# Combine weights of four of eight experts carried through DRAM instead of a matrix product

## The chip, the cores and the metric

The kernel runs on one core of a Trainium2 chip. The metric is the device time of one execution in microseconds (us), as the median of several runs. Five engines work side by side, each through its own list of instructions in order: TensorE (PE in the profile, its weight loads PEld), VectorE (DVE), ScalarE (ACT), GpSimd (POOL) and SyncE (SP), which only issues DMAs. They meet through semaphores.

## The reference, cut to what matters

All of it is float32: x and the context are (16, 128, 256), with 8 experts of inner width 128.

```python
x = x + xattn(ctx, ctx, layernorm(x), ssm_kernel, D, 8)   # a causal convolution per head, weighed by q
h0 = layernorm(x)
logits = h0 @ w_gate                          # 8 experts
topk_w, topk_idx = top_k(softmax(logits), 2)
topk_w = softmax(topk_w)
combine = sum(one_hot(topk_idx, 8) * topk_w[..., None], axis=1)
out = 0
for e in range(8):
    h = gelu(h0 @ W1[e] + b1[e])
    out = out + combine[:, e:e + 1] * (h @ W2[e] + b2[e])
x = x + out
```

## The kernel before, in words

The 16 batches are worked in G = 4 groups of GB = 4, which makes TOK = 512 rows (tokens) to a group. A group passes through two halves. In the first, the attention: for each of eight steps of two heads, GpSimd (`pairs`, L1021) and ScalarE (`square`) make products of the context, TensorE convolves them by a Toeplitz matrix (`convolve`, L307 and L308), VectorE multiplies by q (`times_q`, L747 and L754) and folds (`fold`, L764), and GpSimd folds to the end (`folds`, L1028 and L1034). Then `attention_T` transposes the result and `residual` (L784) adds it to x. In the second, the experts: `norm2` (statistics L717, small steps `mo`), `rstd_2` on GpSimd (a power, L1002), `normed` on ScalarE (L556), `normed_T` on TensorE (L385), the router, and for each expert `up` (TensorE), `gelu` (ScalarE, L577), `weigh` (VectorE, L869), `high` (ScalarE, L583) and `low` (GpSimd L1039 for experts 0 to 3, VectorE L875 for 4 to 7). The last two split the weighed value into two parts for TensorE, and `down` multiplies them with W2.

The halves of neighbouring groups are interleaved by an order written out by hand. Each engine has a function `iteration(t, nxt)`, in which it finishes the experts 2 to 7 of group n = t - 1, the attention of group t, and begins the attention of group t + 1. Iterations 1 and 2 are a loop; iteration 3 has no next group; `last_group` finishes group 3 alone.

The combine weights lie with tokens on the partitions. `combine_T` transposes them, and `combine` on ScalarE (L588) copies the result to `cT`: the weights of 8 experts in 8 rows, and what rounding leaves of them in 8 others. The product `spread(n, e)` (L338) with a matrix of zeros and ones, `pickr`, sets the weights of expert e of all 512 tokens on every partition, in the PSUM buffer `ob_ps[e % 2]`. `weigh` then multiplies `hg` (the gelu) from SBUF by `ob_ps` from PSUM into the ring `hw` of RING = 4 slots, so expert e + 4 takes the slot of expert e when `high` and `low` of expert e have read it. The buffers `ob_ps` also take two of the four results of `down`.

On SP's one queue `next_k(g)` issues two loads of the next context and `store(n)` four stores, in the order of the program; each waits for its semaphores there.

Of the kernel before, what the change touches and what calls it, by code (L numbers as in the profile page):

```python
# [20 lines left out]
E, I = 8, 128  # L21
P = 128
GB = 4
# [13 lines left out]
WARM = 24  # L37
CHUNKS = 4
QR = P // 4
EPS = 1e-5  # L40


def block_kernel(nc, x, k_src, toep_src, d_src, wgate, w1, b1t, w2, b2, out):
# [7 lines left out]
    with ctx:  # L51
# [67 lines left out]
        oh2w = sb("oh2w", [P, GB, E])  # L119
        comb = sb("comb", [P, GB, E])  # L120
        combh = sb("combh", [P, GB, E], F32R)
        comb2 = sb("comb2", [P, GB, 4, P // 4])
        cT = sb("cT", [P, TOK], F32R)

# [6 lines left out]
        w1_raw = hw[:].rearrange("p r (e i) -> p (r e) i", i=I).rearrange("p (c e) i -> p c e i", c=NC)  # L131
        w2_raw = hg[:].rearrange("p r (e l) -> p (r e) l", l=L)

        y_ps = [pb(f"y_ps{i}") for i in range(2)]
# [64 lines left out]
        gelu_ok = sem("gelu_ok")  # L199
        cb_ok = sem("cb_ok")  # L200
        hw_ok = sem("hw_ok")
        hh_ok = sem("hh_ok")
# [24 lines left out]
        def _(sp):  # L227
# [6 lines left out]
            def next_k(g):  # L234

                for i in range(2):
                    sp.wait_ge(kv_ok, g * STEPS + (i + 1) * (STEPS // 2))
                    sp.wait_ge(square_ok, g * STEPS + (i + 1) * (STEPS // 2))
                    load_k(g + 1, i)

            def store(n):

                for t in range(GB):
                    sp.wait_ge(out_ok, n * GB + t + 1)
                    sp.dma_start(out[batches(n, t, 1)].rearrange("b p l -> p b l"),
                                 x_sb[:, batches(n, t, 1), :]).then_inc(stored, 16)
# [18 lines left out]
            next_k(0)  # L265
            with nc.sync.Fori(1, G - 1) as g:
                next_k(g)
                store(g - 1)
            store(G - 2)
            store(G - 1)  # L270
# [6 lines left out]
        def _(pe):  # L277
# [7 lines left out]
            def inputs_T(n):  # L285

                after(pe, cT_ok, n - 1)
                for b in range(GB):
                    pe.wait_ge(xn_ok, n * GB + b + 1)
                    for c in range(NC):  # L290
                        t = nc.tensor.transpose(tr_ps[c][:, b * P:(b + 1) * P],
                                                xn[:, b, c * P:(c + 1) * P], ident[:])
                        if b == GB - 1:
                            t.then_inc(xnT_ps, 1)
# [46 lines left out]
            def outputs(n, t, experts, last=False):  # L341

                if experts[0] == 0:
                    if last:
                        if t == 0:
                            pe.wait_ge(z_ok, (n + 1) * H)
                    elif t < 2:
                        pe.wait_ge(gelu_ok, n * E + 7 + t)
                    else:
                        pe.wait_ge(hw_ok, n * E + 5 + t)  # L350
                if t == 0 and experts[-1] == E - 1:
# [106 lines left out]
            def iteration(t, nxt):  # L458
# [7 lines left out]
                convolve(t, 7)  # L466
                spread(n, 4)
                up(n, 6)
                spread(n, 5)
                up(n, 7)  # L470
# [3 lines left out]
                attention_T(t, nxt)  # L474
                spread(n, 6)
                spread(n, 7)
                if nxt:
# [53 lines left out]
        def _(act):  # L531
# [52 lines left out]

            def combine(n):

                act.wait_ge(cT_ps, n + 1)
                nc.scalar.copy(cT[:], tr_ps[1][:]).then_inc(cT_ok, 1)  # L588

# [13 lines left out]
            def opening():  # L603

                act.wait_ge(consts, 1)
                nc.scalar.mul(nident[:], ident[:], -1.0).then_inc(nident_ok, 1)
                act.wait_ge(consts, 2)
                nc.scalar.copy(pickr[:], pick[:]).then_inc(pick_ok, 1)
# [37 lines left out]
            def iteration(t, nxt):  # L646
# [34 lines left out]
                gelu(t, 1)  # L681
                combine(t)
                gelu(t, 2)
# [18 lines left out]
        def _(dve):  # L702
# [140 lines left out]
            def router_combine(n):  # L843
# [7 lines left out]
                step(nc.vector.tensor_tensor(oh2w[:], oh2[:], wide(tw[:, :, 1]), ALU.mult))  # L851
                step(nc.vector.tensor_tensor(comb[:], oh1w[:], oh2w[:], ALU.add))
                step(nc.vector.tensor_copy(combh[:], comb[:]))
                high = twice(combh[:].bitcast(F32))
                step(nc.vector.tensor_copy(comb2[:, :, 0:2, 0:E], high), wait=False)
                done = step(nc.vector.tensor_tensor(comb2[:, :, 0:2, E:2 * E], twice(comb[:]), high, ALU.subtract),
                            wait=False)
                assert done == ROUTE

            def weigh(n, e, first=False):  # L860

                dve.wait_ge(gelu_ok, n * E + e + 1)
                dve.wait_ge(cb_ok, n * E + e + 1)
                if first:
                    dve.wait_ge(wl_ok, CHUNKS)
                if e >= RING:
                    dve.wait_ge(hh_ok, n * E + e - RING + 1)
                    dve.wait_ge(hl_ok, n * LOW_POOL + e - RING + 1)
                nc.vector.tensor_tensor(hw[:, e % RING, :], hg[:, e % RING, :], ob_ps[e % 2][:],  # L869
                                        ALU.mult).then_inc(hw_ok, 1)  # L870

# [67 lines left out]
            def iteration(t, nxt):  # L939
# [8 lines left out]
                attend_rest(t)  # L948
                weigh(n, 4)
                weigh(n, 5)  # L950
                if nxt:
                    attend(t + 1, 0)
                residual(t)
                dve.wait_ge(x2_ok, (t + 1) * 2)
                weigh(n, 6)
                norm2(t)
                low(n, 4)
                low(n, 5)
                weigh(n, 7)
                if nxt:  # L960
# [37 lines left out]
        def _(pool):  # L998
# [97 lines left out]
            def iteration(t, nxt):  # L1096
# [4 lines left out]
                low(n, 0)  # L1101
                folds(t, 5)
                if nxt:
                    rstd_1(t + 1)
                low(n, 1)
                folds(t, 6)
# [53 lines left out]
```

## Time and profile before

| | |
|---|---|
| median of 3 runs | 216.44 us (216.24 to 216.74) |
| the profiled execution | 217.96 us, of which its span is 216.2 us |
| instructions | 3759 |
| TensorE busy | 198.9 us, 92% of the span |
| VectorE busy | 172.9 us, 80% |
| GpSimd busy | 108.6 us, 50% |
| ScalarE busy | 98.0 us, 45% |
| mean granted clock of TensorE | 0.984 |

The span runs from the program's first instruction to its last; the execution's own time is larger by what lies around it. Busy time counts an engine's instructions and not its waits on semaphores. Matrix products are pipelined, so their durations overlap. The start of a row is in us from the start of the span.

### The profile page before, as it was taken

To read this page: it belongs to the slowest core of one execution; us is meant where nothing else is said; L and a number is where in the kernel's file an instruction comes from. 1 tells how busy PE (TensorE), PEld (TensorE's weight loads), DVE (VectorE), ACT (ScalarE), POOL (GpSimd) and SP (SyncE) were. 2 spreads that over 40 slices of the span, in tenths; PEclk is the share of its full clock that TensorE was granted. 3 is DMA by queue.
4 is the path that set the end of the run, shared out by engine and by line. 5 is a ranking of instruction groups with operands and counts; after the bars stand their busy time and mean duration, and the time that the engine had idled before them with its cause. 6 is when DMAs were issued, how large, how long until landed. Compare 5 with 4: busy or idle time off the path is not lost.

```text
span 216.2 us, 3759 instructions
## 1 busy us (share of the span) xinstructions
PE 198.9 (92%) x1128; PEld 163.2 (75%) x1128; DVE 172.9 (80%) x468; ACT 98.0 (45%) x202; POOL 108.6 (50%) x143
## 2 busy tenths in 40 slices
PE   7597799999799799999999799999997899999995
PEld 7564566757688569799877588898885888988894
DVE  5799999799869999994979999958799772734721
ACT  2573455362543293721633684504534344347600
POOL 6884887466336597653056894570346520008000
PEclk9969999999999999999999999999999699999999
DMA  5999511001002000000240000001000000010011
GB/s 175 382 375 311 168 21 55 2 24 53 0 6 68 0 3 0 0 3 26 84 134 0 0 0 0 0 24 49 24 0 3 0 3 27 6 67 0 0 46 54
DMA packets 9982, 11.86 MB, mean 55 GB/s; under 512 B 1136, under 2 KB 8432, under 8 KB 9968
## 3 DMA queue, kind: packets, MB, share of 16 engines
q1 hardware_dynamic: 9696, 11.43, 16.6%
q10 hardware_dynamic: 272, 0.26, 0.3%
q8 instruction: 7, 0.11, 0.2%
q14 instruction: 7, 0.06, 0.1%
HBM read 9.59 MB, written 2.10 MB: 54 GB/s over the span
## 4 chain that ended last, share of the span: by engine, by line
PE 45%; DVE 30%; ACT 10%; issue 8%; POOL 3%; DMA 2%; DVEq 1%; ACTq 1%; POOLq 0%
PE y_ps L307 7%; DVE z L764 6%; PE m_ps L281 6%; PE m_ps L283 5%; PE m_ps L282 5%; DVE z L747 5%; DVE st L717 4%; ACT xn L556 4%; DVE z L754 4%; PE y_ps L308 3%; DVE hw L869 3%; PE ob_ps L338 2%; ACT hh L583 2%; DMA x_sb<-x 2%; POOL rs L1002 2%
## 5 line engine op out<-in xcount | busy, mean ns | idle before, releaser
L307 PE MATMUL y_ps<-kv,toep 128*128 128x320 f32 x128 | 47.4, 452 | 2.9 <-DVE z L754 2.4
L764 DVE TENSOR_TENSOR z<-z 128x512 f32<-128x512 f32 x64 | 44.0, 693 | 0.1
L1028 POOL TENSOR_TENSOR z<-z 128x128 f32<-128x128 f32 x32 | 16.9, 527 | 51.9 <-DVE z L764 51.9
L1021 POOL TENSOR_TENSOR kv<-kx 128x512 f32<-128x512 f32 x32 | 33.8, 1060 | 0.0
L747 DVE TENSOR_TENSOR z<-y_ps,qx 128x320 f32<-128x320 f32 x64 | 30.8, 481 | 3.0 <-PE y_ps L308 2.9
L308 PEld LDWEIGHTS y_ps<-kv,toep 128*128 128x128 f32 x128 | 24.6, 192 | 10.5 <-issue 0.6
L583 ACT CAST hh<-hw 128x512 fp32r<-128x512 f32 x32 | 19.5, 625 | 28.4 <-DVE hw L869 28.4
L1039 POOL TENSOR_TENSOR hl<-hw,hh 128x512 fp32r<-128x512 f32 x16 | 22.2, 1407 | 19.4 <-ACT hh L583 19.4
L869 DVE TENSOR_TENSOR hw<-hg,ob_ps 128x512 f32<-128x512 f32 x32 | 21.3, 681 | 11.4 <-PE ob_ps L338 9.4
L308 PE MATMUL y_ps<-kv,toep 128*128 128x160 f32 x128 | 28.1, 302 | 0.0
L577 ACT ACTIVATE hg<-m_ps,b_sb 128x512 f32<-128x512 f32 x32 | 21.8, 694 | 13.5 <-PE m_ps L283 13.4
L307 PEld LDWEIGHTS y_ps<-kv,toep 128*128 128x128 f32 x128 | 21.6, 194 | 7.9 <-issue 4.2
L281 PE MATMUL m_ps<-xh,w1h 128*128 128x512 f32 x64 | 26.0, 406 | 1.2 <-ACT hg L577 1.2
L283 PE MATMUL m_ps<-xh,w1l 128*128 128x512 f32 x64 | 25.1, 392 | 0.0
L282 PE MATMUL m_ps<-xl,w1h 128*128 128x512 f32 x64 | 25.0, 391 | 0.0
L754 DVE TENSOR_TENSOR z<-y_ps,qx 128x192 f32<-128x192 f32 x64 | 22.0, 344 | 0.0
L1034 POOL TENSOR_TENSOR o_sb<-z 128x128 f32<-128x128 f32 x32 | 19.6, 611 | 2.7 <-POOL z L1028 0.3
L556 ACT ACTIVATE xn<-x_sb,sh,rs 128x256 f32<-128x256 f32 (+1 forms) x32 | 16.6, 590 | 8.7 <-POOL sh L1004 8.7
L1002 POOL TENSOR_TENSOR rs<-mo,half 128x4 f32<-128x4 f32 x8 | 10.0, 1244 | 15.3 <-DVE mo L725 15.3
L338 PE MATMUL ob_ps<-cT,pickr 128*128 128x512 f32 x32 | 13.2, 455 | 2.3 <-DVE hw L869 2.3
L281 PEld LDWEIGHTS m_ps<-xh,w1h 128*128 128x128 f32 x64 | 12.0, 188 | 3.6 <-ACT hg L577 1.9
L281 PE MATMUL ob_ps<-w2h,hh 128*128 128x256 f32 x48 | 14.1, 293 | 0.4 <-DVE hw L869 0.3
(140 smaller groups left out, 427.2 us busy)
## 6 DMA issues: line engine op xcount, KB each, us to landing
kx<-k SPq DMA_DIRECT2D x8, 384.0 KB, 3.2
toep<-ssm SPq DMA_DIRECT2D x4, 512.0 KB, 7.9
out<-x_sb SPq DMA_DIRECT2D x16, 128.0 KB, 1.7
x_sb<-x SPq DMA_DIRECT2D x1, 1024.0 KB, 11.7
hw<-w SPq DMA_DIRECT2D x2, 512.0 KB, 11.4
hg<-w SPq DMA_DIRECT2D x1, 1024.0 KB, 5.9
x_sb<-x SPq DMA_DIRECT2D x1, 512.0 KB, 6.5
x_sb<-x ACTq DMA_DIRECT2D x1, 256.0 KB, 3.3
```

Source lines behind the costliest of these rows:

```text
L281: nc.tensor.matmul(o, ah, bh, start=start, stop=False)
L282: nc.tensor.matmul(o, ah, bl, start=False, stop=False)
L283: return nc.tensor.matmul(o, al, bh, start=False, stop=stop)
L307: nc.tensor.matmul(yp[:, 0:2 * n], toep[:, h, 0:P], k, start=True, stop=False)
L308: nc.tensor.matmul(yp[:, n:2 * n], toep[:, h, P:2 * P], k[:, 0:n], start=False, stop=True).then_inc(y_ok, 1)
L556: nc.scalar.activation(dst[:, b, :], x_sb[:, batches(g, b, 1), :].rearrange("p b l -> p (b l)"), ACT.Identity, bias=sh[:, b:b + 1], scale= ...
L583: nc.scalar.copy(hh[:, e, :], hw[:, e % RING, :]).then_inc(hh_ok, 1)
L747: nc.vector.tensor_tensor(rows[:, :, 0:NPAIR].rearrange("p c (d i) -> p c d i", d=ND), yv, q_far, ALU.mult)
L754: nc.vector.tensor_tensor(mirror, yv[:, :, 1:ND - 1, :], q_near, ALU.mult).then_inc(z_ok, 1)
L764: nc.vector.tensor_tensor(zz[:, :, 0:n], zz[:, :, 0:n], zz[:, :, n:2 * n], ALU.add).then_inc((fold1, fold2)[k], 1)
L869: nc.vector.tensor_tensor(hw[:, e % RING, :], hg[:, e % RING, :], ob_ps[e % 2][:], ALU.mult).then_inc(hw_ok, 1)
L1021: nc.gpsimd.tensor_tensor(dst, near, far, ALU.mult).then_inc(kv_ok, 1)
```

## The change

For the groups 0 to 2 the weights of the experts 4 to 7 no longer go through `spread` and PSUM. The unsplit weights take a block of their own in `comb2`, so that the transposes bring them to rows 64 to 71; `combine` copies rows 0 to 63 to `cT` (the rest of it is zeroed once) and rows 64 to 71 to `mix_sb`. SP writes `mix_sb` (16 KB) to DRAM and later reads it back twice, each time the rows of two experts (4 KB) to all 128 partitions (512 KB in SBUF), into the two slots of the ring `hw` in which these experts' results will stand: slots 0 and 1 once `high` and `low` of experts 0 and 1 have read them, slots 2 and 3 once those of 2 and 3 have. `weigh_far` multiplies `hg` by that slot in place. The order changes with it: on GpSimd `low(n, 1)` comes ahead of `rstd_1(t + 1)`; on VectorE `low(n, 4)` comes ahead of `norm2(t)`, and the weighings of experts 6 and 7 come behind `low(n, 5)`. Group 3 keeps all eight products. SP's loop is written out.

```diff
+FAR = 4
+FROW = P // 2
...
-        comb = sb("comb", [P, GB, E])
         combh = sb("combh", [P, GB, E], F32R)
         comb2 = sb("comb2", [P, GB, 4, P // 4])
+        comb = comb2[:, :, 2, 0:E]
...
+        mix_sb = pick[FROW:FROW + E, 0:GB, :].rearrange("p e i -> p (e i)")
+        mix = nc.dram_tensor("mix", (G - 1, E, TOK), F32).ap()
...
+            def spread(n):
+
+                sp.wait_ge(mix_ok, n + 1)
+                sp.dma_start(mix[n], mix_sb).then_inc(mix_out, 16)
+
+            def spread_rows(n, i):
+
+                if i == 0:
+                    sp.wait_ge(mix_out, 16 * (n + 1))
+                sp.wait_ge(hh_ok, n * E + 2 * (i + 1))
+                sp.wait_ge(hl_ok, n * LOW_POOL + 2 * (i + 1))
+                row = mix[n, FAR + 2 * i:FAR + 2 * (i + 1)]
+                src = bass.AP(tensor=row.tensor, offset=row.offset, ap=[[0, P], [1, 2 * TOK]])
+                sp.dma_start(hw[:, 2 * i:2 * (i + 1)].rearrange("p e t -> p (e t)"), src).then_inc(spread_in[i], 16)
...
-            with nc.sync.Fori(1, G - 1) as g:
-                next_k(g)
+            for g in range(1, G):
+                spread(g - 1)
+                if g < G - 1:
+                    next_k(g)
+                spread_rows(g - 1, 0)
+                spread_rows(g - 1, 1)
                 store(g - 1)
-            store(G - 2)
             store(G - 1)
...
-                after(pe, cT_ok, n - 1)
+                after(pe, mix_ok, n - 1)
...
-                        pe.wait_ge(hw_ok, n * E + 5 + t)
+                        pe.wait_ge(hw_ok, n * E + 1 + t)
...
-                spread(n, 4)
                 up(n, 6)
-                spread(n, 5)
                 up(n, 7)
...
                 attention_T(t, nxt)
-                spread(n, 6)
-                spread(n, 7)
...
-            def combine(n):
+            def combine(n, last=False):
 
                 act.wait_ge(cT_ps, n + 1)
-                nc.scalar.copy(cT[:], tr_ps[1][:]).then_inc(cT_ok, 1)
+                nc.scalar.copy(cT[0:FROW, :], tr_ps[1][0:FROW, :]).then_inc(cT_ok, 1)
+                if not last:
+                    after(act, mix_out, 16 * n)
+                    nc.scalar.copy(mix_sb, tr_ps[1][FROW:FROW + E, :]).then_inc(mix_ok, 1)
...
+                for t in range(GB):
+                    nc.scalar.mul(cT[FROW:P, t * P:(t + 1) * P], ones[FROW:P, :], 0.0)
...
+            def weigh_far(n, e):
+
+                dve.wait_ge(gelu_ok, n * E + e + 1)
+                dve.wait_ge(spread_in[(e - FAR) // 2], (n + 1) * 16)
+                nc.vector.tensor_tensor(hw[:, e % RING, :], hg[:, e % RING, :], hw[:, e % RING, :],
                                         ALU.mult).then_inc(hw_ok, 1)
...
-                weigh(n, 4)
-                weigh(n, 5)
+                weigh_far(n, 4)
+                weigh_far(n, 5)
                 if nxt:
                     attend(t + 1, 0)
                 residual(t)
                 dve.wait_ge(x2_ok, (t + 1) * 2)
-                weigh(n, 6)
+                low(n, 4)
                 norm2(t)
-                low(n, 4)
                 low(n, 5)
-                weigh(n, 7)
+                weigh_far(n, 6)
+                weigh_far(n, 7)
...
                 folds(t, 5)
+                low(n, 1)
                 if nxt:
                     rstd_1(t + 1)
-                low(n, 1)
```

## Rows read from the trace of the kernel before

**Rows 1.** Stretches: us, span, busy time of PE, PEld, DVE, ACT, POOL, clock, DMA.
```profile
112.00:158.00 46.00, 44.37 (x266) 37.20 (x265) 40.70 (x116) 21.84 (x47) 25.59 (x32) 1.00 0.05 18
...
118.70:123.30 4.60, 3.37 (x17) 2.15 (x16) 4.50 (x13) 2.48 (x5) 3.52 (x4) 1.00 0.00 0
...
134.20:152.60 18.40, 18.30 (x121) 15.96 (x120) 15.50 (x52) 7.28 (x14) 6.88 (x9) 1.00 0.07 24
...
163.50:168.40 4.90, 2.78 (x13) 1.95 (x11) 4.82 (x10) 2.42 (x5) 3.12 (x6) 0.98 0.00 0
...
168.40:171.70 3.30, 3.23 (x14) 3.04 (x15) 1.88 (x3) 0.60 (x2) 2.48 (x3) 0.51 0.00 0
```

**Rows 2.** Chain of waits, 115 to 137 us: start, us, what.
```profile
116.92 1.33 DVE st L717 x4
...
119.33 1.02 POOL rs L1002
...
128.47 1.41 DVE st L717 x4
...
132.00 0.69 DVE hw L869
...
133.74 1.58 ACT xn L556 x3
```

**Rows 3.** TensorE in order of time: start, us, line, operation [idle before].
```profile
120.00 0.51 PE L338 MATMUL ob_ps<-cT,pickr 128*128 128x512 f32 x1 [1.12 <-DVE hw L869]
...
126.25 0.71 PE L338 MATMUL ob_ps<-cT,pickr 128*128 128x512 f32 x2
...
134.22 0.49 PE L385 MATMUL tr_ps<-ident,xn 128*128 128x128 f32 x3
...
168.47 1.97 PE L376 MATMUL tr_ps<-ident,o_sb 128*128 128x128 f32 x8 [2.19 <-POOL o_sb L1034]
```

**Rows 4.** VectorE: two lines' durations (ns min/median/max), then in order of time.
```profile
L869 DVE TENSOR_TENSOR hw<-hg,ob_ps x32: 672/682/690, 62.7 to 204.1; 128x512 f32<-128x512 f32 x32
...
L764 DVE TENSOR_TENSOR z<-z x64: 407/678/1258, 18.0 to 166.6; 128x512 f32<-128x512 f32 x32, 128x256 f32<-128x256 f32 x32
...
123.76 1.27 DVE L869 TENSOR_TENSOR hw<-hg,ob_ps 128x512 f32<-128x512 f32 x2
...
127.86 0.69 DVE L869 TENSOR_TENSOR hw<-hg,ob_ps 128x512 f32<-128x512 f32 x1 [0.31 <-ACT hh L583]
...
159.83 1.26 DVE L764 TENSOR_TENSOR z<-z 128x512 f32<-128x512 f32 x1
```

**Rows 5.** GpSimd in order of time, iterations 1 to 3.
```profile
67.17 1.23 POOL L1021 TENSOR_TENSOR kv<-kx 128x512 f32<-128x512 f32 x1
...
108.97 1.04 POOL L1021 TENSOR_TENSOR kv<-kx 128x512 f32<-128x512 f32 x1
...
116.94 0.46 POOL L1034 TENSOR_TENSOR o_sb<-z 128x128 f32<-128x128 f32 x1
...
126.06 2.54 POOL L1039 TENSOR_TENSOR hl<-hw,hh 128x512 fp32r<-128x512 f32 x2
...
159.25 1.28 POOL L1039 TENSOR_TENSOR hl<-hw,hh 128x512 fp32r<-128x512 f32 x1
...
163.12 1.29 POOL L1039 TENSOR_TENSOR hl<-hw,hh 128x512 fp32r<-128x512 f32 x1
...
168.37 2.51 POOL L1039 TENSOR_TENSOR hl<-hw,hh 128x512 fp32r<-128x512 f32 x2
```

**Rows 6.** DMA issues (KB each, us to landing), and SP in order of time.
```profile
kx<-k SPq DMA_DIRECT2D x8, 384.0 KB, 3.2
...
hg<-w SPq DMA_DIRECT2D x1, 1024.0 KB, 5.9
...
106.81 3.72 SPq L232 DMA_DIRECT2D kx<-k  x2
```

**Rows 7.** ScalarE in order of time, at the first group's combine.
```profile
61.20 0.58 ACT L588 CAST cT<-tr_ps 128x512 fp32r<-128x512 f32 x1
```

More of the change, by code:

```diff
@@ L200, in block_kernel @@
         cb_ok = sem("cb_ok")
+        mix_ok = sem("mix_ok")
+        mix_out = sem("mix_out")
+        spread_in = [sem(f"spread_in{i}") for i in range(2)]
         hw_ok = sem("hw_ok")
@@ L681, in iteration @@
                 gelu(t, 1)
-                combine(t)
+                combine(t, not nxt)
                 gelu(t, 2)
@@ L851, in router_combine @@
                 step(nc.vector.tensor_tensor(oh2w[:], oh2[:], wide(tw[:, :, 1]), ALU.mult))
-                step(nc.vector.tensor_tensor(comb[:], oh1w[:], oh2w[:], ALU.add))
-                step(nc.vector.tensor_copy(combh[:], comb[:]))
+                step(nc.vector.tensor_tensor(comb, oh1w[:], oh2w[:], ALU.add))
+                step(nc.vector.tensor_copy(combh[:], comb))
                 high = twice(combh[:].bitcast(F32))
                 step(nc.vector.tensor_copy(comb2[:, :, 0:2, 0:E], high), wait=False)
-                done = step(nc.vector.tensor_tensor(comb2[:, :, 0:2, E:2 * E], twice(comb[:]), high, ALU.subtract),
+                done = step(nc.vector.tensor_tensor(comb2[:, :, 0:2, E:2 * E], twice(comb), high, ALU.subtract),
                             wait=False)
@@ L862, in weigh @@
                 dve.wait_ge(gelu_ok, n * E + e + 1)
-                dve.wait_ge(cb_ok, n * E + e + 1)
+                dve.wait_ge(cb_ok, n * FAR + e + 1)
                 if first:
@@ L869, in weigh @@
                 nc.vector.tensor_tensor(hw[:, e % RING, :], hg[:, e % RING, :], ob_ps[e % 2][:],
+                                        ALU.mult).then_inc(hw_ok, 1)
+            def weigh_far(n, e):
+                dve.wait_ge(gelu_ok, n * E + e + 1)
+                dve.wait_ge(spread_in[(e - FAR) // 2], (n + 1) * 16)
+                nc.vector.tensor_tensor(hw[:, e % RING, :], hg[:, e % RING, :], hw[:, e % RING, :],
                                         ALU.mult).then_inc(hw_ok, 1)
```

## The prediction

> **What bounds the kernel now.** I read the stretches first, then the chain of waits, then each engine in order of time. In the steady iteration TensorE is busy 44.37 of 46.00 us and VectorE 40.70 [rows 1]: two engines are nearly full, so a third engine or a wait can decide between them. The stretches say where. From 134.2 to 152.6 TensorE is busy 18.30 of 18.40 us, so whatever delays its entry into that stretch delays the end. From 118.7 to 123.3 it is busy 3.37 of 4.60 us and waits. The chain of waits [rows 2] says for what. It runs through VectorE's statistics of the next group (116.92), GpSimd's power (119.33) and ScalarE's normalised rows; then through the second statistics (128.47), the last `weigh` at 132.00 and ScalarE's second normalisation, whose later three rows end at 133.74 + 1.58 = 135.32. TensorE's transposes of those rows start at 134.22 [rows 3] and open the full stretch. So the entry is set by the end of `weigh(n, 7)`, 132.00 + 0.69 = 132.69, because `high(n, 7)` stands ahead of `normed` in ScalarE's order. I take iteration t = 2 as the model of t = 1, and t = 3 apart.
>
> **What is removed.** Four `spread` products in each of three iterations. The pair at 126.25 takes 0.71 us, so at most 0.36 each, 4.3 us for twelve, and `spread(n, 5)` at 120.00 waits 1.12 us for `weigh(n, 3)` [rows 3]. I count all of it as nothing. Experts 4 and 5 stand ahead of the transposes of the next group, which wait for ScalarE's rows that hang on 116.92 and 119.33 [rows 2]; TensorE only arrives earlier at that wait. Experts 6 and 7 stand ahead of `normed_T`, which waits for the rows that end at 135.32. If that cover were gone, a spread would be worth 0.36 us.
>
> **What is added off the path.** ScalarE's second copy `mix_sb` is priced like the first, 0.59 us [rows 7]; it falls in ScalarE's wait for `weigh(t, 0)` and TensorE needs the next gelu only later. The zeroing of `cT` stands in the opening ahead of a wait. SP's write of 16 KB is issued at once. It now stands ahead of the next k load: at t = 1 the first copy starts at 61.20, so the load goes out near 61.2 + 1.2 + 0.5 = 62.9 and lands 3.2 us later [rows 6], at 66.1, and `pairs(2, 0)` wants it at 67.17 [rows 5]. At t = 2 the load moves from 106.81 [rows 6] to about 108.5, with its user at the same place of the next iteration. Both cost nothing; if the copy came 1.1 us later, GpSimd would wait. In both iterations the stores stand behind the broadcasts, and nobody waits for them but the end.
>
> **The broadcast.** 512 KB from 4 KB of DRAM. No row has it. The nearest are the k load, 384 KB in 3.2 us, and the one of 1024 KB in 5.9 us [rows 6]; those two are my bounds. On the line between them 512 KB takes 3.2 + 2.7 x 128/640 = 3.75 us; I take 3.85, since the rows read spread addresses and this one reads the same 4 KB 128 times. From a releasing semaphore to an issue: `pairs` ends at 108.97 + 1.04 = 110.01 [rows 5] and the second k load goes out at 106.81 + 3.72 - 0.35 = 110.18 (the 0.35 is one issue), so 0.2 us. The Trainium skill's page DMA: Bandwidth & Descriptors, section Anatomy of one DMA, fits 2.0 us plus bytes over 436 GB/s, an estimate of 3.2 us here. By it each second landing below is 0.65 us sooner and the result would be near 225.9 us; no row shows a transfer of this size alone.
>
> **First half, experts 4 and 5.** `low(n, 1)` now runs when the fold's output ends, 116.94 + 0.46 = 117.4, and takes 1.28 us [rows 5], to 118.7. The data lands at 118.7 + 0.2 + 3.85 = 122.75; `weigh(n, 4)` ran at 123.76 [rows 4]. It is hidden by 1.0 us. `low(n, 1)` there can hold VectorE's small operations of the statistics for up to 0.4 us, but in its old place it held two folds for as long; I count zero.
>
> **The operand that moved.** `weigh` read one operand from PSUM and took 672 to 690 ns in all 32 places, those under busy GpSimd too. The fold L764 reads both from SBUF and takes from 407 to 1258 ns [rows 4]. The one at 159.83 took 1.26 us: `low` on GpSimd ran from 159.25 for 1.28 [rows 5], and 160.53 + 0.6 is about where the fold ends. So VectorE with two SBUF operands waits for the running GpSimd instruction, and GpSimd then waits for it. The Trainium skill's page SBUF — State Buffer, section Who interferes with whom, calls this an exclusive lock that a VectorE instruction with two SBUF inputs shares with GpSimd and one with a single such input does not. By that rule the twelve far weighings, which gain a second SBUF input, join the contending kind, and the time is the sum below; without it, it is that of the first rival.
>
> At 123.8 GpSimd has the folds, `pairs`, `low(n, 2)` and `low(n, 3)` back to back up to 126.06 + 2.54 = 128.60 [rows 5]. `weigh_far` 4 and 5 and the advanced `low(n, 4)` push in, each 0.6 us (1.27 us for two of this size at 123.76 [rows 4]), and a delayed fold some 0.25: the lows end near 128.60 + 3 x 0.6 + 0.25 = 130.65. With no pushing they end at 128.60.
>
> **Second half, experts 6 and 7.** The data lands at 130.65 + 0.2 + 3.85 = 134.7. VectorE, with the second statistics moved ahead of `weigh_far(n, 6)`, gets there by 133.2 at the latest and waits. Two weighings of 0.6 follow, and `pairs(t + 1, 3)` may be running just then, 0 to 0.5 us: they end at 135.95 to 136.45, where `weigh(n, 7)` ended at 132.69. I take 136.2, so 3.5 us later. ScalarE then has `high` 6, a square and `high` 7 in a row, 0.3 us more than before. Entry into the full stretch: 3.8 us later, in t = 1 and t = 2 each, 7.6 together. Behind the waiting VectorE are `attend(t + 1, 1)`, the lows 6 and 7 and `xl`, all shifted alike, needed by TensorE only after its own shifted entry.
>
> **The clock.** TensorE ran dry for 2.19 us before 168.47 [rows 3] and then had a granted clock of 0.51 for 3.3 us (about 1.2 of 2.4 GHz) [rows 1]; after 1.12 us at 120.00 it stayed at 1.00. Before `normed_T` it now idles about 2.8 us (its `down` waits for `low(n, 3)` at 130.65, runs 4.5 us, and the rows come near 138). Of 3.3 us at half clock, 2.0 lie under the transposes, paced by ScalarE; 1.3 us at half speed cost 0.65 us, twice 1.3. Bounds 0 and 3.3.
>
> **t = 3.** `low(2, 1)` does not move up: it ends at 163.12 + 1.29 = 164.41 [rows 5], the data lands at 168.45, and the lows 2 and 3 hold GpSimd from 168.37. `weigh_far` 4 and 5 alternate with them and end at 170.9 to 172.1; the residual, which followed the first transposes at about 169.6 (half of 168.47 to 170.44 [rows 3]), starts 1.3 to 2.5 us later. I take 1.9; the second landing, near 175.8, comes while the second statistics run.
>
> **Sum.** 7.6 + 1.3 + 1.9 = 10.8 us. The profiled execution of before took 217.96 us for a span of 216.2; the median is 216.44. The span would be about 227.0, its execution 228.8, and the median 227.2 us.
>
> **The rivals.** First, the transfer is late, but the pushing on GpSimd costs nothing. The lows end at 128.60, the data lands at 132.65, the weighings end at 133.9: 1.2 + 0.3 us later, twice, and nothing in t = 3: 3.0 us, 219.4 us. For it speaks that alternation may fall kindly; against it the spread of L764 [rows 4]. Chance 0.20.
>
> Second, reading one DRAM row 128 times is slow, 5.9 us as the largest load. The first half lands at 124.8, 1 us late, the second 2.05 us later than above, in all three iterations: some 6 us more, 233 us. No row speaks for it but that none has this pattern. Chance 0.10.
>
> Third, not slower: VectorE's list between residual and `weigh` 7 holds the same instructions, less the 0.31 us that `weigh(n, 6)` waited at 127.86 [rows 4]. If the data lands by 131.1, the entry comes 0.3 us earlier, twice: 215.8 us. That needs 131.1 - 128.60 - 0.2 = 2.3 us for the transfer and no pushing; the smaller k load takes 3.2 [rows 6]. Chance 0.10, of which half within 0.2% (0.43 us, what the spread 216.24 to 216.74 lets one tell).
>
> **How the numbers follow.** The forecast has 0.60; all its bounds (transfer 3.2 to 4.5, clock 0 to 3.3, collisions) give 223 to 230. The range must reach the first rival, 219.4, and 231.5 on the side of the second, leaving out 0.10 and most of 0.10. Faster 0.05, within 0.2% 0.05, slower 0.90.
>
> **What would show it.** Right: `weigh_far` with durations from 0.68 to over 1 us; VectorE idle ahead of the sixth released by the broadcast; the lows 2 and 3 ending 2 us later against the iteration's start; TensorE idle over 2 us ahead of `normed_T` with the clock at half behind it; no wait ahead of the fourth in t = 1 and 2. Wrong: a broadcast landing in under 2.5 us, `weigh_far` at a steady 0.68 us, or a wait of `pairs` for the k load.

## The result, and the profile after

The changed kernel takes 222.24 us (median of 5 runs, 221.7 to 223.3) where the kernel before, run beside it, takes 216.74 us (216.24 to 217.21): a ratio of 1.0256, 95% interval 1.0226 to 1.0285, or 5.5 us slower. Predicted were 227.2 us, with a range that holds the result: the sign, the mechanism's place and the order of size held, but the sum of 10.8 us was twice what came. The profiled execution after took 223.3 us for a span of 221.6, against 216.2 before, so its span shows a loss of 5.4 us.

I cut the span at the start of `weigh(n, 2)`, the first operation of VectorE in each iteration that the change leaves alone. The iterations t = 1, 2, 3 lasted 45.96, 45.76 and 33.75 us before and last 47.87, 47.62 and 35.75 us after: 1.91, 1.86 and 2.00 us more. The opening is 0.4 us shorter in this execution, and what follows the last iteration, from `weigh(3, 2)` on, is unchanged (20.4 to 20.5 us). Openings vary from one execution to the next, with the granted clock in them, so for single executions I compare iteration lengths below.

From the page of the kernel after, first the line of busy times, then one of the DMA issues (KB each, us to landing):

```profile
PE 196.5 (89%) x1116; PEld 160.6 (72%) x1116; DVE 177.4 (80%) x468; ACT 100.6 (45%) x209; POOL 111.1 (50%) x143
...
hw<-mix SPq DMA_DIRECT2D x6, 512.0 KB, 3.7
```

TensorE lost 2.4 us of work (198.9 before) and VectorE gained 4.5 (172.9 before). The broadcast takes 3.7 us, 3.5 to 3.8 over the six.

The chain of waits after, in t = 2 (start, us, what), which answers to [rows 2]:

```profile
118.43 1.33 DVE st L744 x4
...
128.20 2.49 POOL hl L1073 x2
130.75 3.72 DMA hw<-mix
134.57 0.70 DVE hw L903
...
137.04 1.58 ACT xn L578 x3
```

In [rows 2] the chain went through VectorE's second statistics to the last weighing. Now it leaves VectorE: GpSimd's lows 2 and 3, the broadcast, then the weighing. The last normalised rows end at 137.04 + 1.58 = 138.62, which is 20.86 us after `weigh(n, 2)` at 117.76; before it was 135.32 - 116.25 = 19.07. That is 1.79 us of the 1.86.

VectorE after, in order of time (start, us, line, operation), t = 2 down to 134.57 and then one row of t = 3; it answers to [rows 4]:

```profile
117.76 0.67 DVE L896 TENSOR_TENSOR hw<-hg,ob_ps 128x512 f32<-128x512 f32 x1
...
125.09 1.80 DVE L903 TENSOR_TENSOR hw<-hg,hw 128x512 f32<-128x512 f32 x2
...
128.15 1.28 DVE L811 TENSOR_TENSOR x_sb<-x_sb,tr_ps 128x512 f32 x2
129.47 1.76 DVE L909 TENSOR_TENSOR hl<-hw,hh 128x512 fp32r<-128x512 f32 x1
131.15 1.39 DVE L744 BATCH_NORM_STATS2 st<-x_sb 128x6 f32 x4
...
133.47 0.68 DVE L909 TENSOR_TENSOR hl<-hw,hh 128x512 fp32r<-128x512 f32 x1
134.57 1.29 DVE L903 TENSOR_TENSOR hw<-hg,hw 128x512 f32<-128x512 f32 x2 [0.41 <-DMA hw<-mix]
...
171.78 3.46 DVE L903 TENSOR_TENSOR hw<-hg,hw 128x512 f32<-128x512 f32 x2 [1.25 <-DMA hw<-mix]
```

Three things are to be seen. Ahead of experts 4 and 5 (125.09) VectorE waits for no transfer; ahead of 6 and 7 (134.57) it waits 0.41 us. The pair at 125.09 took 1.80 us where [rows 4] had 1.27, and the advanced `low(n, 4)` at 129.47 took 1.76 us where one alone took 0.68 at 133.47. In t = 3 the transfer is late for experts 4 and 5 already, by 1.25 us, and the pair then takes 3.46 us.

GpSimd after, the same stretches, which answers to [rows 5]:

```profile
125.44 0.90 POOL L1062 TENSOR_TENSOR z<-z 128x128 f32<-128x128 f32 x1
126.42 0.78 POOL L1068 TENSOR_TENSOR o_sb<-z 128x128 f32<-128x128 f32 x1
127.16 1.04 POOL L1055 TENSOR_TENSOR kv<-kx 128x512 f32<-128x512 f32 x1
128.16 2.52 POOL L1073 TENSOR_TENSOR hl<-hw,hh 128x512 fp32r<-128x512 f32 x2
130.64 1.49 POOL L1055 TENSOR_TENSOR kv<-kx 128x512 f32<-128x512 f32 x1
...
135.28 1.48 POOL L1055 TENSOR_TENSOR kv<-kx 128x512 f32<-128x512 f32 x1
...
171.75 2.95 POOL L1073 TENSOR_TENSOR hl<-hw,hh 128x512 fp32r<-128x512 f32 x2
```

The two lows 2 and 3 at 128.16 took 2.52 us, as long as before (2.54), with VectorE's `low(n, 4)` asking in the midst of them.

All weighings of the kernel after by line (ns min/median/max, first and last start):

```profile
L896 DVE TENSOR_TENSOR hw<-hg,ob_ps x20: 673/686/690, 62.3 to 209.5; 128x512 f32<-128x512 f32 x20
...
L903 DVE TENSOR_TENSOR hw<-hg,hw x12: 679/815/1784, 77.2 to 180.6; 128x512 f32<-128x512 f32 x12
```

TensorE after, t = 1 at the first wait and t = 2 at the second, which answers to [rows 3], and then three stretches (us, span, busy time of PE, PEld, DVE, ACT, POOL, clock, DMA):

```profile
75.37 2.16 PE L317 MATMUL tr_ps<-ident,xn 128*128 128x128 f32 x8 [2.02 <-ACT xn L578]
...
137.19 1.91 PE L411 MATMUL tr_ps<-ident,xn 128*128 128x128 f32 x8 [1.53 <-ACT xn L578]
```

```profile
75.00:78.00 3.00, 2.63 (x10) 1.74 (x11) 2.96 (x7) 3.00 (x9) 1.74 (x3) 0.60 0.04 16
...
140.00:143.00 3.00, 3.00 (x23) 2.68 (x21) 3.00 (x8) 1.91 (x4) 1.08 (x2) 1.00 0.00 0
143.00:146.00 3.00, 3.00 (x25) 2.84 (x24) 3.00 (x8) 0.00 (x0) 2.36 (x3) 1.00 0.00 0
```

Ahead of `normed_T` TensorE idles 1.53 us in t = 2, and the clock stays at full speed behind it. Ahead of the first transposes it idles 2.02 us, since two `spread` products left that place, and in t = 1 the granted clock falls to 0.60 of full speed there.

### The profile page after: what moved, and what is told of

Its sections match the earlier page's. It is cut to its first block, busy times and chain, and to the rows that moved or that the text cites. A ratio compares the mean times of both kernels' runs of the same rounds, so it can differ in the third digit from the quotient of the medians.

```text
span 221.6 us, 3701 instructions
## 1 busy us (share of the span) xinstructions
PE 196.5 (89%) x1116; PEld 160.6 (72%) x1116; DVE 177.4 (80%) x468; ACT 100.6 (45%) x209; POOL 111.1 (50%) x143
## 4 chain that ended last, share of the span: by engine, by line
PE 43%; DVE 28%; issue 8%; POOL 7%; DMA 7%; ACT 5%; DVEq 1%; ACTq 0%; POOLq 0%; SPq 0%
DVE z L791 7%; PE y_ps L333 6%; PE m_ps L307 6%; PE m_ps L309 5%; PE m_ps L308 5%; DMA hw<-mix 5%; DVE z L774 5%; DVE z L781 4%; PE y_ps L334 3%; DVE st L744 3%; POOL hl L1073 3%; ACT xn L578 3%; POOL z L1062 2%; PE ob_ps L364 2%; DMA x_sb<-x 2%
## 5 line engine op out<-in xcount | busy, mean ns | idle before, releaser
L333 PE MATMUL y_ps<-kv,toep 128*128 128x320 f32 x128 | 48.0, 458 | 3.0 <-DVE z L781 2.5
L1062 POOL TENSOR_TENSOR z<-z 128x128 f32<-128x128 f32 x32 | 17.8, 557 | 55.1 <-DVE z L791 55.1
L791 DVE TENSOR_TENSOR z<-z 128x512 f32<-128x512 f32 x64 | 42.7, 672 | 0.1
L1055 POOL TENSOR_TENSOR kv<-kx 128x512 f32<-128x512 f32 x32 | 36.5, 1144 | 0.0
L334 PEld LDWEIGHTS y_ps<-kv,toep 128*128 128x128 f32 x128 | 24.9, 195 | 10.8 <-issue 1.0
L1073 POOL TENSOR_TENSOR hl<-hw,hh 128x512 fp32r<-128x512 f32 x16 | 21.7, 1376 | 19.4 <-ACT hh L605 19.4
L333 PEld LDWEIGHTS y_ps<-kv,toep 128*128 128x128 f32 x128 | 21.8, 197 | 7.8 <-issue 4.2
L896 DVE TENSOR_TENSOR hw<-hg,ob_ps 128x512 f32<-128x512 f32 x20 | 13.4, 682 | 10.7 <-PE ob_ps L364 8.5
L307 PE MATMUL m_ps<-w2h,hh 128*128 128x256 f32 x48 | 14.3, 299 | 0.8 <-POOL hl L1073 0.8
L309 PEld LDWEIGHTS m_ps<-xh,w1l 128*128 128x128 f32 x64 | 12.0, 188 | 2.8
```

The lines of the kernel that those rows point to most:

```text
L307: nc.tensor.matmul(o, ah, bh, start=start, stop=False)
L309: return nc.tensor.matmul(o, al, bh, start=False, stop=stop)
L333: nc.tensor.matmul(yp[:, 0:2 * n], toep[:, h, 0:P], k, start=True, stop=False)
L334: nc.tensor.matmul(yp[:, n:2 * n], toep[:, h, P:2 * P], k[:, 0:n], start=False, stop=True).then_inc(y_ok, 1)
L791: nc.vector.tensor_tensor(zz[:, :, 0:n], zz[:, :, 0:n], zz[:, :, n:2 * n], ALU.add).then_inc((fold1, fold2)[k], 1)
L1055: nc.gpsimd.tensor_tensor(dst, near, far, ALU.mult).then_inc(kv_ok, 1)
```

## The experiments

The theory was the prediction's: the second landing behind GpSimd's lows sets the entry of TensorE, and the holds between VectorE and GpSimd add to it. Against it stood three others: that the moves in the order are the cost, that VectorE's own list would be as late without any transfer, and that the products on TensorE were cover rather than cost. All times of a row come from runs beside the kernel before; iteration lengths are from the profiled execution, less those of before.

| kernel | median us | before | ratio (95%) | iterations t = 1, 2, 3 |
|---|---|---|---|---|
| the change | 222.24 | 216.74 | 1.0256 (1.0226 to 1.0285) | +1.91 +1.86 +2.00 |
| order only | 218.42 | 216.87 | 1.0081 (1.0052 to 1.0109) | +0.46 +0.52 +1.33 |
| own slots | 220.61 | 216.87 | 1.0175 (1.0140 to 1.0210) | +1.40 +1.38 +0.88 |
| low 4 back | 221.79 | 216.87 | 1.0214 (1.0177 to 1.0252) | +3.42 +1.85 +0.85 |
| own slots, low 4 back | 220.99 | 216.87 | 1.0188 (1.0158 to 1.0217) | +1.49 +1.44 +0.97 |
| the same, copy from PSUM | 220.76 | 217.00 | 1.0164 (1.0113 to 1.0216) | +0.98 +1.25 +0.69 |
| first half alone | 220.94 | 217.00 | 1.0160 (1.0101 to 1.0218) | +1.35 +1.53 +1.21 |
| own slots, ScalarE moved | 218.58 | 217.00 | 1.0081 (1.0052 to 1.0109) | +0.72 +0.97 -0.16 |
| before, ScalarE moved | 216.53 | 217.00 | 0.9966 (0.9935 to 0.9997) | -0.09 -0.09 -0.80 |
| copy from PSUM, filler | 219.45 | 216.89 | 1.0120 (1.0080 to 1.0159) | +0.94 +0.92 +0.71 |
| ScalarE moved, filler | 218.10 | 216.89 | 1.0061 (1.0042 to 1.0080) | +0.54 +0.52 -0.13 |
| late landing | 229.71 | 216.89 | 1.0598 (1.0552 to 1.0644) | +5.23 +5.22 +2.16 |

**Order only.** The kernel before, with the three moves in the order and nothing else (all products stay):

```diff
-                weigh(n, 6)
-                norm2(t)
                 low(n, 4)
+                norm2(t)
                 low(n, 5)
+                weigh(n, 6)
                 weigh(n, 7)
...
+                low(n, 1)
                 if nxt:
                     rstd_1(t + 1)
-                low(n, 1)
```

> The kernel before with the three moves of the order alone (GpSimd's low 1 ahead of the power; VectorE's low 4 ahead of the second statistics; the weighings of experts 6 and 7 behind low 5); all weights still come by matrix product. Theory L (the second broadcast's landing, late because its slots come free late, sets the weighings 6 and 7): no landing here, so within 1 us of before. Theory P (VectorE with two SBUF operands is held by GpSimd): low 4 ahead of the statistics meets GpSimd's lows 2 and 3 and is held up to 1.1 us in two iterations, so 0.5 to 2 us slower than before. Theory O (the order itself costs): about 5 us slower, as the change.

It is 1.5 us slower and not 5, so the order alone is not the cost. The rows of VectorE and TensorE in its t = 1:

```profile
81.58 1.15 DVE L875 TENSOR_TENSOR hl<-hw,hh 128x512 fp32r<-128x512 f32 x1
...
85.58 1.28 DVE L869 TENSOR_TENSOR hw<-hg,ob_ps 128x512 f32<-128x512 f32 x2
```

```profile
86.31 0.38 PE L281 MATMUL ob_ps<-w2h,hh 128*128 128x256 f32 x1 [0.95 <-DVE hw L869]
```

`low(n, 4)`, moved to where GpSimd runs its lows, is held 0.47 us beyond its 0.68, and the weighings end 16.81 us after `weigh(n, 2)`, against 16.43 before. The rest is a wait that the change itself does not have: with the old products, `down` needs `ob_ps` back from the weighings 6 and 7, now behind everything, and TensorE waits 0.95 us (2.09 us in t = 3). So in this kernel the order puts the weighings 0.38 us later in t = 1 and 2; the rest comes with a wait that belongs to this mixture. What the order costs in the change, where `low(n, 4)` is held longer (1.76 us), can't be read from here.

**Own slots.** The change, with the broadcasts into a buffer of their own, issued as soon as the rows are in DRAM, so that no landing is late:

```diff
+        far = sb("far", [P, FAR, TOK])
...
-                sp.wait_ge(hh_ok, n * E + 2 * (i + 1))
-                sp.wait_ge(hl_ok, n * LOW_POOL + 2 * (i + 1))
+                if n > 0:
+                    sp.wait_ge(hw_ok, n * E)
...
-                nc.vector.tensor_tensor(hw[:, e % RING, :], hg[:, e % RING, :], hw[:, e % RING, :],
+                dve.wait_ge(hh_ok, n * E + e - RING + 1)
+                dve.wait_ge(hl_ok, n * LOW_POOL + e - RING + 1)
+                nc.vector.tensor_tensor(hw[:, e % RING, :], hg[:, e % RING, :], far[:, e - FAR, :],
```

> The change, with the broadcasts going into a buffer of their own as soon as the row is in DRAM, so that they land some 10 us earlier; the weighing still reads two SBUF operands, and writes the ring. No wait of VectorE for a broadcast is left. L: most of the loss goes, within 1 us of before. P: only the waits of 0.43, 0.41 and 1.25 us that the trace shows go, so about 2 us faster than the change and 3.4 us slower than before.

No weighing waits for a DMA any more, and 3.7 of the 5.5 us stay. The weighings end at 17.62 instead of 18.12 (both t = 1 and 2, from `weigh(n, 2)`), 0.5 us earlier; in t = 3 the iteration is 1.1 us shorter. So the late landing is worth 2.1 us by the iterations and 1.8 by the losses of the medians (5.5 and 3.7). The theory that the landing is nearly all of the loss missed; behind it, VectorE's list was late by almost as much.

**Low 4 back.** The change with `low(n, 4)` behind the statistics, where it stood before. A copy of 4 elements to a partition takes its old place, for the semaphore on which the statistics wait:

```diff
-                low(n, 4)
+                nc.vector.tensor_copy(lrec[:], tden[:])
                 norm2(t)
+                low(n, 4)
```

> The change, with VectorE's low 4 back behind the second statistics (and one small copy ahead of them). L: VectorE only waits longer for the landing, the time stays within 0.5 us of the change, since the landing is at the same place. P: the hold of low 4 by GpSimd (1.76 us instead of 0.68) goes from the path, 1 us in each of two iterations, 2 us faster than the change.

The statistics start 0.5 us earlier (12.88 instead of 13.40), yet the weighings still begin at 16.68 and 16.80 us, behind the broadcast, as VectorE's row in t = 2 shows:

```profile
135.77 1.29 DVE L903 TENSOR_TENSOR hw<-hg,hw 128x512 f32<-128x512 f32 x2 [0.32 <-DMA hw<-mix]
```

That is within 0.2 us of where they began in the change (16.84 and 16.81), so with the landing in place the advance of `low(n, 4)` costs nothing in these two iterations. The +3.42 of t = 1 goes with its clock, 0.96 from 82 to 92 us and 0.87 from 92 to 102, which is 1.7 us of full speed; the loss of the median, 4.9 us, is 0.6 below that of the change.

**Both.** Own slots and low 4 back:

> The change with both: own buffers filled early, and low 4 back behind the second statistics. If landing and hold are two paths of nearly the same length, as the trace suggests (the landing came 0.41 us after VectorE was ready), each alone gives little and both together give back about 1.4 us in each of two iterations and 1.5 in the third: 1 to 1.5 us slower than before. L: same as with the own buffers alone. P: same as with low 4 moved alone, plus 2 us.

No better than own slots alone: 4.1 us slower than before where 1 to 1.5 were expected. The row says why: the small copy, put in so as to cost nothing, is itself held. Its VectorE and GpSimd in t = 2:

```profile
128.63 1.23 DVE L992 COPY lrec<-tden 128x4 f32<-128x4 f32 x1
```

```profile
127.33 2.51 POOL L1077 TENSOR_TENSOR hl<-hw,hh 128x512 fp32r<-128x512 f32 x2
```

It ends at 129.86, with GpSimd's pair (129.84): a copy of 4 elements from SBUF to SBUF waited for a running low. So I read the copy's operand from PSUM instead.

**The same, copy from PSUM.**

```diff
-                nc.vector.tensor_copy(lrec[:], tden[:])
+                nc.vector.tensor_copy(lrec[:], tr_ps[0][:, 0:GB])
```

> As e4 (own buffers filled early, low 4 behind the second statistics), but the small copy ahead of the statistics reads PSUM instead of SBUF, so that GpSimd can't hold it: in e4 it took 1.23 us and stood for low 4. Theory H (two parallel paths, the landing and the holds of VectorE by GpSimd, each enough for about 1.3 us per iteration): with both gone only the longer weighings 4 and 5 (0.36 us per iteration) are left, 0.4 to 1.2 us slower than before. Rival C (TensorE's longer idle time ahead of the first transposes, 1.8 instead of 1.1 us, and the clock after it): as e2 and e4, 3.5 to 4 us slower than before.

The copy now takes 0.16 us at the same place beside the same lows:

```profile
129.79 0.16 DVE L992 COPY lrec<-tr_ps 128x4 f32<-128x4 f32 x1
```

That shows the hold by one changed operand. But 3.8 us of loss stay, where the theory asked for 0.4 to 1.2: it missed, and the rival's 3.5 to 4 came. With neither a late landing nor a held low 4, the residual still starts 10.86 and 11.28 us after `weigh(n, 2)` (10.04 before), and the weighings end at 17.17 and 17.48 (16.43 before).

**First half alone.** The change for experts 4 and 5; experts 6 and 7 keep products, place and order:

```diff
-                spread_rows(g - 1, 1)
...
+                spread(n, 6)
+                spread(n, 7)
...
-                low(n, 4)
+                weigh(n, 6, 5)
                 norm2(t)
+                low(n, 4)
                 low(n, 5)
-                weigh_far(n, 6)
-                weigh_far(n, 7)
+                weigh(n, 7, 6)
```

> The change for experts 4 and 5 alone; 6 and 7 come by matrix product again, in the places and the order of before (weighing 6, second statistics, low 4, low 5, weighing 7). Theory H: no second landing and no low 4 ahead of the statistics; in iterations 1 and 2 the longer weighings 4 and 5 are left, 0.4 us each, in iteration 3 the landing for experts 4 and 5 and their meeting with GpSimd's lows, 1.5 us: 1.5 to 2.5 us slower than before. Were the first half the larger part of the loss, it would be 4 us or more slower.

3.9 us instead of the 1.5 to 2.5 expected: the half whose transfer is hidden in t = 1 and 2 costs as much as both halves do with an early landing (3.8 us, copy from PSUM), and 3.9 of the change's 5.5. The second half alone was not run, so how the two add up is not shown. The stretches of the last two kernels, copy from PSUM and first half, have the clock in common (us, span, busy times, clock, DMA), the one and then the other:

```profile
72.00:82.00 10.00, 7.93 (x37) 5.94 (x36) 9.52 (x25) 6.92 (x20) 7.18 (x10) 0.83 0.01 2
118.00:131.00 13.00, 11.06 (x53) 8.36 (x52) 12.06 (x33) 7.67 (x21) 10.19 (x12) 0.87 0.02 9
```

```profile
72.00:82.00 10.00, 7.88 (x35) 5.62 (x34) 9.15 (x25) 6.78 (x20) 7.19 (x9) 0.83 0.17 54
118.00:131.00 13.00, 11.04 (x49) 8.11 (x48) 11.54 (x30) 7.76 (x21) 10.11 (x13) 0.87 0.11 40
```

Both stretches stand at 1.00 in the kernel before and in order only, which keep all products there. But they do so too in own slots, low 4 back, which lacks them:

```profile
72.00:82.00 10.00, 7.35 (x39) 5.04 (x38) 9.81 (x23) 7.12 (x20) 7.30 (x9) 1.00 0.01 2
118.00:131.00 13.00, 10.61 (x60) 7.96 (x59) 12.78 (x32) 7.36 (x21) 10.01 (x12) 1.00 0.02 9
```

So the products' absence does not bring the fall each time, and in this kernel the clock is not the main loss: one of its executions had a mean clock of 1.000 and still took 220.61 us. The question of how much the clock takes led to the filler.

**Filler.** The copy-from-PSUM kernel with the products `spread(n, 4)` and `spread(n, 5)` back on TensorE, computed and read by nobody:

```diff
+            def filler(n, e):
+
+                pe.wait_ge(hw_ok, n * E + e - 1)
+                nc.tensor.matmul(ob_ps[e % 2][:], pickr[:, e, :], cT[:], start=True, stop=True)
...
+                filler(n, 4)
                 up(n, 6)
+                filler(n, 5)
                 up(n, 7)
```

> e5 with the two products of experts 4 and 5 put back on TensorE in their old places, their results unread (work that only fills). Theory C (what is left in e5 is TensorE's clock: without these products it idles 1.8 to 2.0 us ahead of the first transposes, and the granted clock then fell to 0.72 to 0.84 in the stretch behind it): with the fill it idles some 1.1 us as before, the clock stays, and more work makes the kernel 1.5 to 3 us faster than e5, 0.5 to 2 us slower than before. Theory H alone: the fill changes nothing or costs up to 0.5 us, 3.5 to 4.5 us slower than before.

The same stretches with the filler:

```profile
72.00:82.00 10.00, 8.04 (x43) 6.04 (x43) 9.85 (x25) 7.13 (x20) 7.39 (x9) 1.00 0.01 2
118.00:131.00 13.00, 11.04 (x64) 8.51 (x64) 12.64 (x38) 7.13 (x20) 9.40 (x11) 1.00 0.00 1
```

The clock is full and the residual starts at 10.40 us in both iterations. Of what this gains, the weighings' end keeps 0.01 us in t = 1 and 0.32 in t = 2 (17.16), since the first of the statistics' small steps then meets GpSimd's `pairs` (VectorE and GpSimd in t = 2):

```profile
129.52 0.72 DVE L754 TENSOR_TENSOR mo<-st 128x4 f32<-128x4 f32 x1
```

```profile
129.18 1.03 POOL L1066 TENSOR_TENSOR kv<-kx 128x512 f32<-128x512 f32 x1
```

The iterations are 0.04 and 0.33 us shorter; most of the rest of the 1.2 us by which the losses of the medians differ (3.8 and 2.6) lies in the openings of these two executions, which vary, and the two intervals overlap.

The other executions say the same of the clock: its mean was 0.961 to 0.969 in the four of copy from PSUM and 0.977 to 0.992 in the four with the filler (0.961 to 0.984 in ten of own slots, ScalarE moved, and 0.991 to 0.992 in eleven when it too has the filler). And in all profiled executions with experts 4 and 5 weighed from SBUF, the residual of t = 1 and 2 starts at 10.39 to 10.41 us where the clock was full up to it, and at 10.78 to 11.44 where it had fallen. So it is shown that the two products help to keep the clock up, and a fall goes with a residual 0.4 to 1.0 us later; on the iterations it is worth a few tenths of a microsecond, not the 1.5 to 3 us that its theory expected.

**ScalarE moved.** Everything so far runs through one order on ScalarE: `high(n, 6)` and `high(n, 7)` stand ahead of `normed`, so TensorE's rows wait for the last weighing, however it gets its weights. Two kernels put both behind the rows, one on the copy-from-PSUM kernel, one on the kernel before (which also gets `weigh(n, 7)` ahead of `low(n, 4)`):

```diff
-            def normed(g):
+            def normed(g, n=None):
...
+                if n is not None:
+                    high(n, 6)
+                    high(n, 7)
...
-                high(n, 6)
...
-                high(n, 7)
-                normed(t)
+                normed(t, n)
```

> As e5, and ScalarE's high 6 and 7 moved behind its second normalisation, so that the weighings 6 and 7 no longer stand ahead of it. H: the entry into the full stretch is then set by the statistics, about 1.5 us sooner, and TensorE, without the four products, arrives about 0.9 us sooner than before: 2 to 3.5 us faster than before. C: 1 to 2 us slower than before.

> The kernel before with the same move on ScalarE, and weighing 7 ahead of low 4 on VectorE; all weights by matrix product. The normalised rows come about 0.65 us sooner and TensorE arrives as before: 1 to 2 us faster than before. If it is as fast as e7, the way through DRAM earns nothing even without its delays.

On the copy-from-PSUM kernel this takes 2.2 us away (218.58 beside 220.76, same chip), but it stays 1.6 us slower than before: H's 2 to 3.5 us faster missed, and C's 1 to 2 us slower came. On the kernel before it gives a ratio of 0.9966 (0.9935 to 0.9997), the one version in this study below the kernel before, by 0.5 us of the 1 to 2 expected. Its row of ScalarE in t = 1 shows the wait that is left:

```profile
86.35 2.08 ACT L556 ACTIVATE xn<-x_sb,sh,rs 128x256 f32 x4 [4.38 <-POOL sh L1005]
```

The rows now wait for GpSimd's power behind the statistics, and no more for a weighing; they start 16.29 us after `weigh(n, 2)` instead of 17.00. Yet t = 1 and 2 are only 0.09 us shorter. About half of the 0.7 us goes into a wait of TensorE for VectorE a little later, which the kernel before does not have (t = 2):

```profile
138.40 0.81 PE L307 MATMUL y_ps<-kv,toep 128*128 128x320 f32 x2 [0.38 <-DVE z L755]
```

Most of what this execution gains is in t = 3 (0.80 us), and 0.46 us of that is there at the residual already: the clock was still full under the transposes that it waits for, where the kernel before had 0.51 [rows 1]. So rows that come earlier are worth much less here than later ones cost in the change.

**ScalarE moved, filler.** The first of those two with the filler as well:

> e7 with the same fill. C: 1.5 to 3 us faster than e7, that is 1.5 us faster than before to level with it; if it comes out faster than e8, the products of experts 6 and 7 taken from TensorE are worth something once nothing else waits. H alone: as e7, 1.5 to 2 us slower than before.

218.10 us: the best kernel with the weights through DRAM, with the landing early, low 4 out of the way, the clock full in all three iterations and the wait on weighings gone. Its loss is 0.4 us smaller than without the filler, where 1.5 to 3 were expected, and it is still 1.6 us above the kernel before with ScalarE moved (216.53; the kernel before ran at 216.89 and 217.00 beside the two). Only two of the four products are off TensorE in it; with all four off, 218.58 us. Taking them off earns nothing in any of these kernels.

**Late landing.** The change with one more broadcast of 512 KB, into a buffer that nobody reads, ahead of the second on the same queue:

```diff
+                if i == 1:
+                    if n > 0:
+                        sp.wait_ge(spare_in, 16 * n)
+                    sp.dma_start(spare[:].rearrange("p e t -> p (e t)"), src).then_inc(spare_in, 16)
```

> The change, with one more broadcast of 512 KB into a spare buffer issued just ahead of the second one in each iteration, so that the second lands about 1.2 to 1.7 us later. L: in iterations 1 and 2, where VectorE waits for that landing, the time goes up one for one, 2.4 to 3.4 us slower than the change in all; in iteration 3, where it has landed before VectorE is ready, less than 1 us. H or C alone: less than 1 us slower than the change.

VectorE and TensorE in its t = 2, and the stretch behind:

```profile
138.86 1.29 DVE L910 TENSOR_TENSOR hw<-hg,hw 128x512 f32<-128x512 f32 x2 [2.09 <-DMA hw<-mix]
```

```profile
141.48 1.91 PE L418 MATMUL tr_ps<-ident,xn 128*128 128x128 f32 x8 [3.02 <-ACT xn L585]
```

```profile
144.00:147.00 3.00, 3.00 (x11) 2.41 (x10) 2.75 (x6) 0.77 (x3) 1.19 (x2) 0.54 0.00 0
```

VectorE's wait grows from 0.41 to 2.09 us, the weighings and TensorE's entry come 1.65 to 1.69 us later, one for one: the landing does set the entry in the change. But the iterations grow by 3.32 and 3.36 us. The other half is the clock: TensorE idles 3.02 us ahead of `normed_T` instead of 1.53, and the granted clock then is 0.54 for 3 us. 3.0 x 0.46 = 1.4 us of full speed are gone, and 1.7 counted from 143 to 147 us (0.57), while TensorE is busy throughout. The whole loss grows by 7.3 us where L expected 2.4 to 3.4: L's step from landing to entry held, and the clock behind it was left out. In t = 3 the iteration grows by 0.16 us.

## Why the prediction was right or wrong

**Right, with their sizes.** The broadcast was put at 3.85 us and took 3.7. The Trainium skill's page DMA: Bandwidth & Descriptors, section Anatomy of one DMA, gives its fit for transfers that GpSimd issues; the estimate of 3.2 us was worked out from it for one that SP issues. The trace has 3.5 to 3.8 for these six, and the measurement decides. Experts 4 and 5 in t = 1 and 2 wait for no transfer: `low(n, 1)` ends at 120.17 in t = 2, the broadcast goes out at 120.25 and lands near 123.95, 1.1 us ahead of the weighing (1.0 predicted). Experts 6 and 7 wait for theirs. SP's rearranged queue and `mix_sb` cost nothing that a trace shows. t = 3 came out as worked: weighing 4 starts 6.40 us after `weigh(n, 2)` (the landing predicted at 168.45 - 162.01 = 6.44), the pair alternates with GpSimd's lows (3.46 and 2.95 us), and the iteration is 2.00 us longer (1.9 predicted). That last agreement has some luck in it: the kernel before ran there at a clock of 0.51 [rows 1] and the change at 1.00 (171 to 186 us), which the prediction did not reckon with.

**Right in kind, mis-sized: the pushing on GpSimd.** That VectorE with two SBUF operands and GpSimd hold each other is shown (0.68 to 1.78 us for L903 against 0.67 to 0.69 for L896; the copy's 1.23 against 0.16). The Trainium skill's page SBUF — State Buffer, section Who interferes with whom, states this as an exclusive lock, and the traces agree. One thing is wider than the prediction had it: the copy that was held has a single SBUF input, so one such input can be enough, while `weigh`, with one too, was not held in any of its 20 places. What failed is "each 0.6 us": the prediction let three VectorE instructions push GpSimd by a full duration each, and a fold by 0.25, 2.05 us in all. The lows 2 and 3 ended 12.92 us after `weigh(n, 2)` instead of 12.35: 0.57. The rows add up to it. The two far weighings pushed a fold and an output each: 0.90 and 0.78 instead of 0.46, so 0.44 and 0.32, while the weighings themselves started 0.18 us earlier: 0.76 - 0.18 = 0.58. `low(n, 4)` pushed the lows by nothing. It came at 129.47 while the second of them was starting, waited for it to end at 130.68, and pushed `pairs` behind them (1.49 instead of 1.04), which nobody on the path waits for. In these rows whoever finds the other running waits; what is pushed is the next instruction of the engine that ran.

**The weighings and ScalarE.** With the lows 1.48 us earlier than supposed, the landing 0.27 sooner after them and no collision at 134.57 (there VectorE came first, and it was `pairs` at 135.28 that took 1.48 us), the weighings end at 18.11 instead of 19.95 us, 1.68 later than before and not 3.5. ScalarE's three operations in a row added 0.11, not 0.3. Together 1.79 us in place of 3.8, in two iterations: of the 5.0 us by which the sum exceeds the 5.8 us of the three iterations, 4.0 are this.

**The clock.** 1.3 us predicted, none found behind `normed_T`. The idle time was put too long: it followed from the 3.8 us above (2.8 us idle; 1.25 and 1.53 measured). Late landing supplies it, 3.02 us, and there the clock falls to 0.54 and takes 1.4 us or more. But a long idle time does not bring the fall by itself, as the prediction took it to: in t = 3 of the change TensorE idles 2.89 us ahead of `normed_T`, and the clock stays at 1.00. What the prediction had at nothing was the other wait, ahead of the first transposes: "TensorE only arrives earlier at that wait" is right for the rows, but TensorE's idle time there grew from 1.12 (ahead of `spread(n, 5)`) to as much as 2.02 us, and in some iterations the clock fell. In the change itself this is swallowed: the residual of t = 1 starts 0.39 us later than that of t = 2, and the statistics of both at 13.40 and 13.39, behind the held low 4.

**The first rival.** It named 1.5 us twice from a late transfer without pushing, and nothing in t = 3. Its first part came near (1.9), its second failed. The result lies between the two cases, as the pushing does. It is also below the 223 to 230 us that the forecast's own bounds gave; the range holds it because it was stretched to reach this rival. Of the signs named, three came: weighings of up to 1.78 us, VectorE's wait ahead of the sixth, none ahead of the fourth. Two did not: the lows ended 0.57 us later and not 2, and TensorE idled less than 2 us ahead of `normed_T` in t = 1 and 2, with the clock full behind it.

**What the prediction didn't see.** It took the landing for the one thing that sets the entry. It is the latest of several that lie within a microsecond: landing (weighings end at 18.1), VectorE's list with low 4 held (17.6 in own slots), the same without it (17.2 to 17.5), before 16.43. What makes up the last step, 0.7 us with a full clock in the filler kernel, can be added up from the rows: 0.36 from the held weighings 4 and 5, some 0.55 from the small steps of the statistics, the first of which then meets GpSimd (0.72 us instead of 0.17), and 0.1 from the added copy, less the 0.31 us that `weigh(n, 6)` waited before [rows 4]. I haven't tried a version that moves those away, so this part is read and not tested.

## What to carry to other kernels

A product taken off a full engine is worth only what waits for it; if it stood ahead of a wait, it was cover, and its absence can cost clock. Before moving an operand from PSUM to SBUF, list which GpSimd instructions run at that place, and charge a hold to whichever engine comes second, once. When the undoing of the supposed cause gives back less than it was charged, look for the next path of almost equal length; here the move that gave back most, 2.2 us, was on the engine that all of them pass through, ScalarE's order.

## What the runs showed of the hardware that was not expected

A hold does not scale with the work: a copy of 4 elements to a partition took 1.23 us (SBUF to SBUF) beside GpSimd's lows, and 0.16 us when it read PSUM. An operation put in as a free placeholder can cost more than what it replaces.

Work that nobody reads can leave a kernel no slower: with two unread products in each of three iterations the granted clock in 72 to 82 us rose from 0.83 to 1.00, and no iteration got more than 0.02 us longer. The length of the idle time ahead does not tell whether the clock falls. Ahead of the first transposes, 2.02 us went with a fall in t = 1 of the change (0.60) and with a full clock in t = 1 of own slots, low 4 back. Ahead of `normed_T`, 1.38 us went with a fall in t = 1 of low 4 back, and 2.89 us with a full clock in t = 3 of the change. What decides between these is left open.
